# Criss-cross attention on eight cores: another order of VectorE's and ScalarE's row-stage steps, and a fourth PSUM bank for row scores

## The edit

VectorE's round had the order: `xa_hi`, `xa_lo`, maximum, queries. It becomes `xa_hi`, queries, maximum, `xa_lo`, and the queries of groups 0 and 1 are moved one round earlier. ScalarE keeps `kq` of group 1 ahead of the rounding, as it did for group 0, and `kq` of the last group (23) one round earlier, right behind that of group 22; the exponentials change from four rounds behind to three at group 18 instead of 17, and stay three behind to the end, where groups 19 to 23 were two behind. With that, `kq` of group 23 stands ahead of the exponentials of group 19. The row scores rotate over four PSUM banks instead of three, and five idle matmuls near the end of the stage become three.

```diff
-    A_KQ, A_S, IDLE_A = (0, 1, 4), (2, 7, 3), 5
+    A_KQ, A_S, IDLE_A = (0, 1, 4), (2, 6, 7, 3), 5
...
             if g in (0, GR - 1):
-                stay_warm(7 if g == 0 else 5, IDLE_A)
+                stay_warm(7 if g == 0 else 3, IDLE_A)
...
-        pipeline(GR, [(0, within(keep_kq, 0, 1)), (2, split_high), (0, within(keep_kq, GR - 3, GR)), (-4, within(exp_rows, 0, LATE - 2)),
-                      (-3, within(exp_rows, LATE - 2, LATE)),
-                      (0, within(keep_kq, 1, GR - 3)), (-2, within(exp_rows, LATE, GR))])
+        pipeline(GR, [(0, within(keep_kq, 0, FIRST)), (2, split_high), (0, within(keep_kq, GR - 3, GR - 1)),
+                      (1, within(keep_kq, GR - 1, GR)), (-4, within(exp_rows, 0, LATE - 1)), (-3, within(exp_rows, LATE - 1, GR)),
+                      (0, within(keep_kq, FIRST, GR - 3))])
...
-        pipeline(GR, [(2, within(split_high, FIRST, GR)), (2, split_low), (-3, within(max_rows, 0, LATE)), (-1, move_q_rows),
-                      (-2, within(max_rows, LATE, GR)), (0, scale_bias)])
+        pipeline(GR, [(2, within(split_high, FIRST, GR)), (0, within(move_q_rows, 0, 2)), (-1, within(move_q_rows, 2, GR)),
+                      (-3, within(max_rows, 0, LATE)), (2, split_low), (-2, within(max_rows, LATE, GR)), (0, scale_bias)])
```

## The program it belongs to

```python
q = einsum('bhwc,cd->bhwd', x, Wq) + bq
k = einsum('bhwc,cd->bhwd', x, Wk) + bk
v = einsum('bhwc,cd->bhwd', x, Wv) + bv
sv = einsum('bhwc,bgwc->bhwg', q, k)      # along the column
sv = where(eye(H), -1e30, sv)
sh = einsum('bhwc,bhuc->bhwu', q, k)      # along the row
a = softmax(concatenate([sv, sh], axis=-1), axis=-1)
y = (einsum('bhwg,bgwc->bhwc', a[..., :H], v)
     + einsum('bhwu,bhuc->bhwc', a[..., H:], v)) * gamma
out = y + x
```

## Where the time went without the edit

| what | value |
|---|---|
| median time | 494.26 us |
| the profiled execution | 494.71 us, span of its slowest core (core 5) 493.1 us |
| spans of all cores | 491.2 to 493.1 us, granted TensorE clock 0.997 to 1.000 |
| busy over the span | PE 98%, PEld 92%, VectorE 65%, ScalarE 40%, GpSimd 24% |
| a round of the row stage, steady state | VectorE starts `xa_hi` at 72.12 and again at 75.15 us: 3.03 us |
| VectorE in this round | `xa_hi` 0.43, `xa_lo` 1.23, maximum 0.55, queries 0.62 us |
| ScalarE keeps the last group's `kq` | from 88.00, 0.58 us |
| GpSimd's first gather | starts at 88.72 us |
| TensorE's first column mixing | starts at 100.12 us |

### One profiled run, no edit

The page is one execution under the profiler, slowest core; times in us unless marked ns, Lnnn a source line. Parts: engine busy times, 40 slices in busy tenths (PEclk is TensorE's granted clock), DMA queues, the critical chain, the costliest instruction groups (busy, mean ns, idle before and its releaser), DMA issues.

```text
span 493.1 us, 14477 instructions; the slowest of 8 cores (491.2 to 493.1 us)
## 1 busy us (share of the span) xinstructions
PE 481.3 (98%) x5140; PEld 451.9 (92%) x5140; DVE 321.7 (65%) x529; ACT 197.9 (40%) x605; POOL 119.2 (24%) x133
## 2 busy tenths in 40 slices
PE   8999998899999999999999999999999999999997
PEld 4688997679999999999999999999999999999997
DVE  3799997677666765476665565556666665566662
ACT  4489997567777778431111111111111112111110
POOL 5477773763444300110000000000010001000000
PEclk9999999999999999999999999999999999999999
DMA  7989995547777778987888887888788887888543
GB/s 212 325 310 324 256 281 175 128 140 166 180 181 175 183 172 208 230 221 195 213 215 225 225 215 206 221 227 221 213 214 213 216 210 203 226 226 216 168 149 129
DMA packets 39765, 103.71 MB, mean 210 GB/s; under 512 B 5648, under 2 KB 11792, under 8 KB 39696
## 3 DMA queue, kind: packets, MB, share of 16 engines
q1 hardware_dynamic: 39696, 102.78, 77.4%
HBM read 80.35 MB, written 22.41 MB: 208 GB/s over the span
## 4 chain that ended last, share of the span: by engine, by line
PE 78%; DVE 7%; issue 6%; DMA 4%; POOL 1%; SPq 1%; ACT 1%; DVEq 1%; ACTq 0%; POOLq 0%
PE bank L574 16%; PE bank L586 14%; PE bank L665 14%; PE bank L666 14%; PE bank L670 14%; PE bank L467 4%; DMA xa<-xt 3%; DVE q_rows L820 2%; PE bank L520 2%; DVE nmax_row L805 2%; DVE xa_hi L786 2%; DMA xc<-x 2%; POOL k_cols L447 1%; POOL q_cols L446 1%; ACT xa_hi L691 0%
## 5 line engine op out<-in xcount | busy, mean ns | idle before, releaser
L665 PE MATMUL bank<-mix_hi,w_v_hi 128*128 128x384 f32 x384 | 131.4, 342 | 0.0
L666 PE MATMUL bank<-mix_hi,w_v_lo 128*128 128x384 f32 x384 | 129.1, 336 | 0.0
L940 DVE TENSOR_TENSOR mix_sum<-bank,mixed 128x384 f32<-128x384 f32 (+2 forms) x100 | 76.0, 822 | 50.5 <-PE bank L586 50.2
L574 PE MATMUL bank<-pt_cols,xc 128*128 128x96 f32 x768 | 91.9, 276 | 1.7 <-DMA xc<-x 0.6
L574 PEld LDWEIGHTS bank<-pt_cols,xc 128*128 128x128 f32 x768 | 88.5, 192 | 2.9 <-issue 2.7
L457 POOL TENSOR_TENSOR e_in<-e_in,factor_t 96x384 f32<-96x384 f32 x24 | 21.6, 900 | 258.9 <-DMA e_in<-row_exps 232.9
L670 PE MATMUL bank<-mix_lo,w_v_hi 128*128 128x384 f32 x384 | 82.3, 335 | 0.0
L983 DVE SCALAR_TENSOR_TENSOR xo<-bank,bias_out,xo 128x384 f32<-128x384 f32 x96 | 56.8, 612 | 31.2 <-PE bank L670 31.2
L759 ACT COPY pt_rows<-bank 128x288 f32<-128x288 f32 x24 | 9.6, 400 | 157.1 <-PE bank L467 157.1
L665 PEld LDWEIGHTS bank<-mix_hi,w_v_hi 128*128 128x128 f32 x384 | 72.1, 188 | 0.1
L666 PEld LDWEIGHTS bank<-mix_hi,w_v_lo 128*128 128x128 f32 x384 | 72.2, 188 | 0.0
(11 more groups left out here) (67 smaller groups left out, 525.6 us busy)
## 6 DMA issues: line engine op xcount, KB each, us to landing
xc<-x SPq DMA_DIRECT2D x96, 192.0 KB, 3.7
xr<-x SPq DMA_DIRECT2D x96, 192.0 KB, 5.2
xo<-xt SPq DMA_DIRECT2D x24, 768.0 KB, 7.5
out<-xo SPq DMA_DIRECT2D x23, 768.0 KB, 4.9
xa<-xt SPq DMA_DIRECT2D x22, 768.0 KB, 8.6
row_exps<-e_rows SPq DMA_DIRECT2D x24, 144.0 KB, 4.3
e_in<-row_exps SPq DMA_DIRECT2D x24, 144.0 KB, 5.0
xa<-xt SPq DMA_DIRECT2D x8, 192.0 KB, 5.5
```

What stands on the lines that cost most here:

```text
L574: last = nc.tensor.matmul(bank[B_Z[s]][:, k * H:(k + 1) * H], xc[n % XC][:, k * P:(k + 1) * P], pt_cols[i % 2][:, s * H:(s + 1) * H], star ...
L665: nc.tensor.matmul(y, w_v[0][:, k, cols], mix_hi[g % 2][:, k, :], start=k == 0, stop=False)
L666: nc.tensor.matmul(y, w_v[1][:, k, cols], mix_hi[g % 2][:, k, :], start=False, stop=False)
L940: return nc.vector.tensor_tensor(mix_sum[g % 2][:, :, cols], bank[C_Z[r]][:, 0:KC * W].rearrange("c (k w) -> c k w", k=KC)[:, :, at], mixe ...
```

## A guess before measuring

VectorE was taken to bound the row stage's steady rounds (14.01 of 15 us busy). The last kq 5.7 us earlier (1.9 + 1.7 + 1.0 + 1.1), less 0.7 us, gave 5.0 us: 489.3 us, range 487.0 to 492.3.

## Measured

Run time went down by 0.86%.

The changed kernel takes 490.99 us (five runs, 488.61 to 491.21) against 494.26 us (493.93 to 494.48): a ratio of 0.9914, 95% interval 0.9896 to 0.9932, or 3.3 us less. The profiled execution took 488.66 us, and its slowest core spans 487.1 us where it was 493.1. The spans of the eight cores have a mean of 485.9 us instead of 492.2, so the traces show 6.4 us less. The difference between 3.3 and 6.4 us is a matter of single cores: in the three runs at 491 us one core spanned 489.5 to 489.7 us, 2.0 to 3.0 us above the next, while the others spanned 484.1 to 487.7 us, much as in the trace (483.7 to 487.1).

What follows compares the result with a forecast made beforehand.

Steps and rivals of the forecast that it cites:

- The stall at the end: End of the row stage: waits of 1.9 us and a lowered TensorE clock worth 1.7 us, both expected to go.
- one chain of waits: End of the row stage: ScalarE's 1.65, VectorE's 2.01 and TensorE's 1.91 us waits, counted once as 1.9 us gained.
- the halved clock of the last projection: TensorE's last projection in the row stage: a granted clock pulling the stretch to 0.89, about 1.7 us to be regained.
- TensorE running ahead: Row stage: queries coming earlier in the round let TensorE run about 1 us ahead in phase, counted as 1.0 us.
- Who removes the stall: End of the row stage: 1.9 and 1.7 us go because the last exponentials no longer stand ahead of ScalarE's last rounding.
- The steady rounds and the start: Row stage: 0.7 us gained over 20 steady rounds, at most 0.07 us a round, and 0.4 us at the start.
- the collision with GpSimd: Row-stage rounds: GpSimd's subtraction starts first and slows VectorE's xa_lo (2.11 instead of 1.23 us earlier), losing part of the gain.
- The strongest way to the other side: Row stage: xa_lo grows 0.2 us over 22 rounds (4.4 us), column exponentials come 2 us later: 495.0 us; slower had 0.04.
- What is given back: Start of the column stage: five sets of exponentials instead of three after the last kq may delay column exponentials, 0.7 us.

## Looking back

### Why the direction and size were right and the split was not

**The main cause.** The last `kq`, on which the column stage waits, comes about 6.8 us earlier, measured from a core's first wide rounding, that of group 2 on ScalarE (73.61 to 66.78 us on the mean of eight cores), and nearly all of it reaches the end of a core's span (a mean of 492.2 us before, 485.9 after), because the last stages keep their length (392.46 and 392.74 us behind the first column mixing). Both new orders do it, and their effects overlap: ScalarE's order alone shortens that distance by 3.3 us and the kernel to 492.00 us; VectorE's alone by 4.8 us and to 490.19 us; both by 6.8 us and to 488.72 us with three banks. The parts would sum to 8.1 us. The fourth bank and the number of idle matmuls move the time by nothing that could be measured: with both orders, three or four banks and three or five idle matmuls, the four sets run after the first gave 488.33 to 488.76 us.

**The stall at the end: right in sum, and partly by luck.** The prediction took 1.9 us for one chain of waits (ScalarE 1.65 us for a maximum, behind it VectorE 2.01 us, behind it TensorE 1.91 us), 1.7 us for the halved clock of the last projection and 1.0 us for TensorE running ahead, 4.6 us in all. From VectorE's last `xa_hi` to the last `kq` it was 9.48 us and is 5.24, so 4.2 us; on the slowest core of the profile before it was 9.8 us, so 4.6. The waits are gone from the trace. Within the sum the clock was overrated: in the trace before, the two cores that kept the full clock there needed 8.61 us and the others 9.6 to 9.8, so the half clock (1.2 GHz instead of 2.4) cost 1.0 to 1.2 us, not 1.7. The first and last matmul of the last projection and the last `kq`, on core 4 at full clock and then on core 5, both of the kernel before:

```profile
84.22 0.42 PE L484 MATMUL bank<-xa_hi,w_kq_hi 128*128 128x384 f32 x1
86.24 0.34 PE L491 MATMUL bank<-xa_lo,w_kq_hi 128*128 128x384 f32 x1
87.00 0.60 ACT L698 ACTIVATE kq<-bank,bias_kq 128x384 f32<-128x384 f32 x1
...
84.01 0.47 PE L484 MATMUL bank<-xa_hi,w_kq_hi 128*128 128x384 f32 x1
87.48 0.42 PE L491 MATMUL bank<-xa_lo,w_kq_hi 128*128 128x384 f32 x1
88.00 0.58 ACT L698 ACTIVATE kq<-bank,bias_kq 128x384 f32<-128x384 f32 x1 [1.06 <-PE bank L491]
```

The projection takes 3.47 us instead of 2.02 between these starts, 1.45 us more, and about 0.2 of that was hidden: at full clock the last `kq` has no wait for TensorE, as ScalarE was still at exponentials. The rest was underrated: on the two cores at full clock the stretch shrank by 3.4 us, where the chain and TensorE's running ahead were given 2.9. The two were not measured apart.

**Who removes the stall: either order.** The prediction gave it to ScalarE's order, and gave VectorE's order 1.0 us of phase and 1.1 us of faster rounds and start. ScalarE's order alone does shorten the stretch from last `xa_hi` to last `kq`, by 3.1 us to 6.36 us. But VectorE's order alone shortens it by 2.6 us to 6.89 us, though ScalarE still waits 1.54 us for the maximum. VectorE then has 1.17 us of other work (the queries and the maximum) between its rounding and `xa_lo`, and ScalarE's late rounding is done by the time that it is needed. Together they give 4.2 us and not 5.7. Part of what both give is the clock: with either order alone the granted clock of that stretch is 1.00 on all eight cores, which is worth 0.9 us on the mean (9.48 against 8.61 us).

**The steady rounds and the start: undersized.** The prediction gave the rounds 0.7 us and the start 0.4 us, 1.1 together; it was 2.6 (from the first wide rounding to VectorE's last `xa_hi` 64.1 us before and 61.5 after, means of the cores). Over the 17 rounds from group 6 to group 23 VectorE takes 50.0 us instead of 51.6, so 1.6 us, and all of it is VectorE's order: with that alone it is 50.0 us too, with ScalarE's alone 51.6. (One round, near 42 us, grows instead, on core 3 from 3.02 to 3.26 us, as GpSimd's subtraction reaches 0.57 us into its `xa_lo`.) The other 1.0 us are the start up to group 6 (12.5 to 11.5 us), in which VectorE's order was changed as well (the queries of group 1 ahead of an `xa_lo`): it is 11.9 us with VectorE's order alone and 12.3 with ScalarE's alone. In the kernel before, a round of 3.03 us went as the starts below show: 0.53 from `xa_hi` to `xa_lo`, 1.26 to the maximum, 0.59 to the queries, 0.65 to the next `xa_hi`.

```profile
72.12 0.43 DVE L786 CAST xa_hi<-xa 128x512 fp32r<-128x512 f32 x1
72.65 1.23 DVE L793 TENSOR_TENSOR xa_lo<-xa,xa_hi 128x1024 fp32r<-128x1024 f32 x1
72.75 2.27 POOL L408 TENSOR_TENSOR xa_lo<-xa,xa_hi 128x512 fp32r<-128x512 f32 x1 [0.76 <-DVE xa_hi L786]
73.91 0.55 DVE L805 TENSOR_REDUCE nmax_row<-bank 96x4 f32<-96x384 f32 x1
74.50 0.62 DVE L820 TENSOR_SCALAR q_rows<-bank,bias_kq 64x384 f32<-64x384 f32 x1
75.15 0.43 DVE L786 CAST xa_hi<-xa 128x512 fp32r<-128x512 f32 x1
```

After, `xa_hi` to the queries is 0.45 us (the 0.08 us are the step to the result that was just written, now hidden), and `xa_lo` to the next `xa_hi` 1.23 us, although `xa_lo` itself is recorded at 1.30: the next instruction starts 0.07 us before its recorded end. So two steps shrank, 0.08 and 0.03 us, where the prediction allowed for the first alone. The 0.31 us a round that TensorE's score loads waited, read there as a wait for the queries, is put down to "issue" by the row; the load started 0.22 us behind the queries' end (75.12 and 75.34 us), as it did at the end of the stage (0.23 us), where the matmul's row names the queries, so the reading holds, and the wait is gone. That the collision with GpSimd takes part of the gain back, as it said, is seen: where no GpSimd subtraction ran ahead (the last `xa_lo` with VectorE's order alone) the next instruction follows 1.14 us behind the start of `xa_lo`, recorded at 1.23. The collision thus costs 0.09 us in every round, and without it the round would be about 2.82 us (an estimate, 2.91 less 0.09).

**The strongest way to the other side** was that GpSimd and VectorE collide in every round, `xa_lo` grows by 0.2 us, and the time comes to 495.0 us. It grew by 0.07 us (1.23 to 1.30), because GpSimd's subtraction, started 0.17 us behind the queries' start, needs 1.29 us and ends 0.23 us into `xa_lo`. Over 20 rounds the 0.09 us of each come to 1.8 us, not 4.4, and they are already in the round of 2.91 us. Against the 2.11 us of an `xa_lo` that began 0.24 us behind a GpSimd subtraction, almost all of the overlap is avoided. The Trainium skill, GPSIMD Engine Reference, Specifications, says that GpSimd shares its SBUF interfaces with VectorE and contends with VectorE instructions of two SBUF inputs. The traces agree: GpSimd's subtraction took 2.27 us beside VectorE's two-input `xa_lo` and takes 1.29 us beside the maximum and the queries, which read PSUM.

**What is given back: oversized.** The prediction took off 0.7 us, as five sets of exponentials instead of three follow the last `kq`. From there to the first column mixing it is 12.40 us instead of 12.30. With three banks and five idle matmuls it is 13.03 us, so 0.7 us was near the price of the queue with the old bank count. The fourth bank takes it away (12.33 us with five idle matmuls); fewer idle matmuls alone take part of it (12.60 us with three banks and three). That this does not show in the time of the runs (488.72 us with three banks and five idle matmuls, 488.35 with four and three) means that it is smaller than the scatter of a median of eight cores' slowest.

**Why 490.99 us and not 488.4 us.** A second set of five runs of the same kernel gave 488.35 us (487.18 to 489.02). The forecast of 489.3 us lies between the two sets, and that is in part luck. It had the last `kq` 5.7 us earlier where it came 6.8, and took off 0.7 us where 0.1 were lost, so the traces' spans fell by 6.4 us and not by 5.0; single slow cores then cut the gain of the first set's median to 3.3 us. In that set three of five runs had one core at a granted clock of 0.993 to 0.997 that ended 2.0 to 3.0 us behind the next. In a trace of a variant (the changed kernel with five idle matmuls) such a core is seen: ScalarE waits 2.90 us for an input, TensorE pauses 2.31 us, its granted clock then halves for a stretch, and with the same row stage the core ends 1.4 us behind the next. A late start is not the only way to a slow core, though: in the trace with three banks and three idle matmuls the slowest core began at the usual time and lost 0.8 us or more in the last stages, at a clock of 1.00. The lowered clocks of the first set's three runs make the late start the likelier cause, but it is not shown, since only the profiled run left a trace; why there were three of five there and none of five in the repetition stays open.

### What to carry to other kernels

Where one engine is full and another feeds it, put the full engine's own independent work between its first product and the step that needs the other engine's half: here it cost the full engine nothing, hid the step to its own result, and absorbed lateness of the other (2.0 us of idle time down to 0.5 without touching ScalarE's order). At the end of a stage look for the one product that the next stage waits for and move everything that it doesn't need behind it. Two changes that shorten the same chain don't add up (3.3 and 4.8 us gave 6.8), so try each one alone before crediting either.

### What the runs showed of the hardware

- In these traces the one that starts second pays when GpSimd and VectorE both subtract from SBUF: GpSimd took 2.27 us when VectorE's `xa_lo` began 0.10 us ahead of it (VectorE 1.23 us), and VectorE took 2.11 us when GpSimd had begun 0.24 us ahead (GpSimd 1.27 us).
- Records of VectorE overlap at some steps and not at others. The rounding behind an `xa_lo` started 0.07 us before its recorded end (65.81 + 1.30 = 67.11, the next at 67.04 us), and the last maximum with VectorE's order alone 0.09 us before it (77.32 + 1.23 = 78.55, the next at 78.46 us); the maximum behind an `xa_lo` of the kernel before started 0.03 us behind it (72.65 + 1.23 = 73.88, the next at 73.91 us), and one that needed the result of the one ahead started 0.10 us behind its end (72.12 + 0.43 = 72.55, the next at 72.65 us).
- In the changed kernel the stretch from a core's last `xa_hi` to its last `kq` is 5.22 to 5.26 us on all eight cores, and from group 6 to group 23 it is 50.0 to 50.1 us. What differs between cores is when the first inputs land (the first wide rounding starts at 12.85 to 15.10 us) and how long the last stages take (391.9 to 393.6 us). With the metric at the slowest of eight cores, both are a part of the time: the slowest core of that trace, at 487.1 us, is not the one that began last but one whose last stages took 393.6 us.
